# Loads of a streamed matrix cut into quarter-size DMAs that alternate between two partition quadrants

**Profile.** The page is one execution under the profiler, slowest core; times in us unless marked ns, Lnnn a source line. Parts: engine busy times, 40 slices in busy tenths (PEclk is TensorE's granted clock), DMA queues, the critical chain, the costliest instruction groups (busy, mean ns, idle before and its releaser), DMA issues.

```text
span 991.8 us, 8382 instructions
## 1 busy us (share of the span) xinstructions
PE 951.9 (96%) x2758; PEld 465.0 (47%) x2758; DVE 757.7 (76%) x1158; ACT 219.4 (22%) x813; POOL 177.7 (18%) x104
## 2 busy tenths in 40 slices
PE   3996999999999999999999999999979999999997
PEld 1442444444445455454554444444434444444477
DVE  2678999888987766777667777777778977887774
ACT  0536445566311011110111000000015111101112
POOL 1756667876200000000000000000003000000000
PEclk9997999999999999999999999999999999999999
DMA  9999999999999798888978999999975799999900
GB/s 236 330 323 327 288 298 310 302 288 275 300 337 327 259 297 252 272 265 267 307 247 269 307 305 301 307 302 319 293 238 170 250 347 318 293 296 276 306 11 22
DMA packets 155707, 273.73 MB, mean 276 GB/s; under 512 B 6000, under 2 KB 34704, under 8 KB 155664
## 3 DMA queue, kind: packets, MB, share of 16 engines
q1 hardware_dynamic: 79936, 137.34, 46.1%
q10 hardware_dynamic: 75328, 135.31, 43.8%
q0 software_dynamic: 400, 0.54, 0.2%
HBM read 271.07 MB, written 2.10 MB: 275 GB/s over the span
## 4 chain that ended last, share of the span: by engine, by line
PE 86%; ACTq 5%; DVE 4%; ACT 4%; DMA 1%; issue 1%; DVEq 0%
PE agg L912 77%; ACTq L260 3%; PE agg L879 3%; ACT projected L420 2%; PE y L978 2%; ACTq L284 1%; DMA raw<-in_adj 1%; DVE turned L671 1%; PE y_own L994 1%; PE y_own L947 1%; PE y L976 1%; ACT odd L467 1%; DVE clipped L690 0%; DVE degree L688 0%; PE own_turned L935 0%
## 5 line engine op out<-in xcount | busy, mean ns | idle before, releaser
L671 DVE STREAM_TRANSPOSE turned<-raw 128x1024 f32<-128x1024 f32 x496 | 604.2, 1235 | 184.7 <-PE agg L912 157.5
L912 PE MATMUL agg<-turned,odd 128*128 128x512 f32 x960 | 421.8, 594 | 2.1 <-ACT odd L522 1.1
L912 PEld LDWEIGHTS agg<-turned,odd 128*128 128x128 f32 x960 | 179.3, 191 | 212.2 <-issue 204.1
L912 PE MATMUL agg<-turned,even 128*128 128x512 f32 x512 | 231.4, 610 | 10.9 <-DMA even<-in_x 5.9
L912 PE MATMUL agg<-turned,projected 128*128 128x512 f32 x512 | 220.6, 592 | 0.0
L367 POOL TENSOR_TENSOR projected<-raw 128x1024 f32<-128x1024 f32 x64 | 148.7, 2362 | 76.0 <-ACT projected L420 47.7
L912 PEld LDWEIGHTS agg<-turned,even 128*128 128x128 f32 x512 | 98.2, 195 | 132.0 <-issue 111.4
L912 PEld LDWEIGHTS agg<-turned,projected 128*128 128x128 f32 x512 | 97.0, 190 | 120.5 <-issue 120.3
L420 ACT ACTIVATE projected<-projected 128x256 f32<-128x256 f32 x256 | 102.4, 403 | 21.3 <-issue 15.8
L408 POOL TENSOR_TENSOR even<-even,normed_t 128x512 f32<-128x512 f32 x7 | 8.9, 1265 | 500.3 <-ACT normed_t L509 500.3
L461 ACT ACTIVATE std<-var_eps 128x4 f32<-128x4 f32 x30 | 6.2, 205 | 245.5 <-DVE var_eps L737 245.5
(11 more groups left out here) (123 smaller groups left out, 332.9 us busy)
## 6 DMA issues: line engine op xcount, KB each, us to landing
raw<-in_adj SPq DMA_DIRECT2D x114, 1024.0 KB, 13.9
raw<-in_adj ACTq DMA_DIRECT2D x114, 1024.0 KB, 15.6
raw<-in_adj SPq DMA_DIRECT2D x20, 512.0 KB, 15.0
raw<-in_adj ACTq DMA_DIRECT2D x20, 512.0 KB, 15.7
raw<-in_adj SPq DMA_DIRECT2D x16, 256.0 KB, 9.0
raw<-in_adj ACTq DMA_DIRECT2D x16, 256.0 KB, 9.7
out<-even SPq DMA_DIRECT2D x28, 64.0 KB, 13.4
even<-in_x SPq DMA_DIRECT2D x8, 128.0 KB, 12.2
```

What stands on the lines that cost most here:

```text
L671: done = nc.vector.transpose(turned[:, p % TURNED_RING].rearrange("p b (g r) -> p g b r", g=GROUPS), squares)
L912: last = nc.tensor.matmul(agg[:, k % 2, :], operand, turned[:, p % TURNED_RING, b, :], start=n == 0 and b == 0, stop=n == PAIRS - 1 and b ...
```

**Starting point.**

| | before |
|---|---|
| median of 3 runs | 993.87 us (993.7 to 996.17) |
| profiled execution, own time | 993.62 us |
| its span | 991.8 us |
| TensorE (PE) matmul busy | 951.9 us (96%) |
| VectorE (DVE) busy | 757.7 us (76%) |
| ScalarE (ACT) busy | 219.4 us (22%) |
| DMA, mean over the span | 276 GB/s |
| adj loads of 1024 KB | 114 on each queue |
| adj loads of 512 KB / 256 KB | 20 / 16 on each queue |

**Task.**

```python
x = _layernorm(x + _L0_gnn_ref(x, adj, ...))   # (adj @ x + beta*x) / (rowsum(adj) + beta) @ kernel + bias
x = _layernorm(x + _L1_gnn_ref(x, adj, ...))   # relu([x, adj @ x] @ W.T + b)
x = _layernorm(x + _L2_gnn_ref(x, adj, ...))   # leaky(batchnorm(adj @ (x @ W) + b))
x = _layernorm(x + _L3_gnn_ref(x, adj, ...))   # x @ W_self + (adj @ x / clip(rowsum(adj), 1)) @ W_neigh
```

**Change tried.** A DMA of a whole slab holds 4 row groups of one quadrant in place of all 16, a DMA of a half slab 8 in place of 16. The DMAs of one queue go to its two quadrants by turns. A whole slab thus takes 8 DMAs on each queue in place of 2, a half slab 4 per half in place of 2; bytes, packets' length, the order of the slabs and the points at which loads are issued stay. The waits count the greater number of DMAs. The last chunk, which had 4 DMAs a quadrant already, has as many as before, by turns.

```diff
+HALF_SET, WHOLE_SET = 8, 4
...
-        def load_part(engine, i, q, h):
+        def load_rows(engine, i, quadrants, columns_read, size, first, loaded):
...
-            half = slice(HALF * h, HALF * (h + 1))
-            engine.dma_start(raw[lanes(q), i % RAW_RING, :, half], adj_slabs[a, s, slab_part(k, t), q][:, :, half],
-                             ).then_inc(slab_loaded[i % RAW_RING] if h else half_loaded[i], 16)
+            groups = slice(first, first + size)
+            for q in quadrants:
+                if k == LAST:
+                    rows = adj_by_block[a, s, t, q][:, first // size, :, columns_read]
+                else:
+                    rows = adj_slabs[a, s, slab_part(k, t), q][:, groups, columns_read]
+                engine.dma_start(raw[lanes(q), i % RAW_RING, groups, columns_read], rows).then_inc(loaded, 16)
+
+        def load_part(engine, i, quadrants, h, part):
+
+            load_rows(engine, i, quadrants, slice(HALF * h, HALF * (h + 1)), HALF_SET, HALF_SET * part,
+                      slab_loaded[i % RAW_RING] if h else half_loaded[i])
...
                 for h in range(2):
-                    for q in quadrants:
-                        load_part(engine, i, q, h)
+                    for part in range(GROUPS // HALF_SET):
+                        load_part(engine, i, quadrants, h, part)
...
-                for q in quadrants:
-                    if k == LAST:
...
-                    else:
-                        engine.dma_start(raw[lanes(q), i % RAW_RING, :, :], adj_slabs[a, s, t, q],
-                                         ).then_inc(slab_loaded[i % RAW_RING], 16)
+                for first in range(0, GROUPS, WHOLE_SET):
+                    load_rows(engine, i, quadrants, slice(0, WIDTH), WHOLE_SET, first, slab_loaded[i % RAW_RING])
+
+        def sets(i):
+
+            return GROUPS // (HALF_SET if i <= HALVED else WHOLE_SET)
...
-            engine.wait_ge(half_loaded[i], LOAD)
+            engine.wait_ge(half_loaded[i], LOAD * sets(i))
...
-            engine.wait_ge(slab_loaded[i % RAW_RING], LOAD * (i // RAW_RING + (BLOCK_SET if i // SLABS == LAST else 1)))
+            engine.wait_ge(slab_loaded[i % RAW_RING], LOAD * sum(map(sets, range(i % RAW_RING, i + 1, RAW_RING))))
...
-                        load_part(act, loading, 2 + f % 2, f // 2)
+                        load_part(act, loading, (2, 3), f // 2, f % 2)
```

More of the change, by code:

```diff
@@ L253, in free_slab @@
                 engine.wait_ge(rows_folded, FOLDS * (held + 1))
-        def load_part(engine, i, q, h):
+        def load_rows(engine, i, quadrants, columns_read, size, first, loaded):
             k, t = divmod(i, SLABS)
             a, s = divmod(k % CHUNKS, BLOCK_SET)
-            half = slice(HALF * h, HALF * (h + 1))
-            engine.dma_start(raw[lanes(q), i % RAW_RING, :, half], adj_slabs[a, s, slab_part(k, t), q][:, :, half],
-                             ).then_inc(slab_loaded[i % RAW_RING] if h else half_loaded[i], 16)
+            groups = slice(first, first + size)
[8 more added lines that the diff above has]
+                      slab_loaded[i % RAW_RING] if h else half_loaded[i])
         def load_slab(engine, i, quadrants):
             k, t = divmod(i, SLABS)
-            a, s = divmod(k % CHUNKS, BLOCK_SET)
             if i <= HALVED:
                 for h in range(2):
-                    for q in quadrants:
-                        load_part(engine, i, q, h)
+                    for part in range(GROUPS // HALF_SET):
+                        load_part(engine, i, quadrants, h, part)
                     if k == 0:
@@ L272, in load_slab @@
             else:
-                for q in quadrants:
-                    if k == LAST:
-                        for b in range(BLOCK_SET):
-                            engine.dma_start(raw[lanes(q), i % RAW_RING, QUADRANTS * b:QUADRANTS * (b + 1), :],
-                                             adj_by_block[a, s, t, q, :, b]).then_inc(slab_loaded[i % RAW_RING], 16)
-                    else:
-                        engine.dma_start(raw[lanes(q), i % RAW_RING, :, :], adj_slabs[a, s, t, q],
-                                         ).then_inc(slab_loaded[i % RAW_RING], 16)
+                for first in range(0, GROUPS, WHOLE_SET):
+                    load_rows(engine, i, quadrants, slice(0, WIDTH), WHOLE_SET, first, slab_loaded[i % RAW_RING])
+        def sets(i):
+            return GROUPS // (HALF_SET if i <= HALVED else WHOLE_SET)
         def load_x(engine, a, h, quadrants):
```

**Outcome.** The kernel now needs 2.9% more time.

The changed kernel takes 1023.07 us (1022.17 to 1026.03) against 994.12 us of the kernel before timed beside it: a ratio of 1.0286, 95% interval 1.0269 to 1.0303. It is slower by about 29 us. Its profiled execution took 1022.68 us with a span of 1020.8 us.

The account below looks back on a forecast made before the run. The prediction took TensorE to bound the kernel from about 100 us on. It summed 993.9 + 6 (start-up) + 4 (layer one) + 2 (batchnorm turn) - 3 (alternating loads) = 1002.9, forecast 1003 us, 8 times in 10 within 989 to 1013.

Parts of the forecast that it names:

- TensorE bounds the kernel from about 100 us on: Whole kernel after the start-up: TensorE busy for all of 110 to 160 us, so a faster load wins nothing.
- Eight issues take 4.8 us in place of 0.9: ScalarE's issuing per slab: about 3.9 us more, of which some 0.5 us hides behind work already handed to ScalarE.
- The start-up: TensorE's waits at 83 us (turn behind row degrees) and 94 us (copy of agg): 3 us lost at each, 6 in all.
- The rest of layer one: Copy of agg at 151.82 us: 3.4 us of delay exceeds perhaps 2 us of slack; about 4 us over six chunks.
- The batchnorm turn: At 746 us, where the load stands in ScalarE's chain: about 2 us lost.
- The other side: Early loads a tenth or more faster free ScalarE some 9 us sooner, ending near 987 us; faster by over 0.3%: 0.22.

**Why the prediction was right in direction and wrong in size.**

The main cause of the measured outcome (1023.07 us in place of 994.12, where 1003 us was forecast) is ScalarE's time to issue eight DMAs in place of two at its two loads per chunk of layer one. That layer's loop (copy of `agg`, TensorE's degree sums, `row_degrees`, VectorE's variance, normalizing, load, row sums, next copy) took 32.08 us round after the change, while TensorE's chunk takes 28.8 us; the excess came back from chunk to chunk. With ScalarE's whole slabs alone put back to two large DMAs the kernel took 994.41 us; with SyncE's alone put back it took 1020.93 us.

- *TensorE bounds the kernel from about 100 us on, and faster loads win nothing there.* Right for the kernel before. After the change it no longer holds in layer one, where TensorE waited for the copies of `agg` for 13.3 us in all from 100 us on. In layers two to four it holds, but for the entry to layer two and the batchnorm turn.
- *Eight issues take 4.8 us in place of 0.9.* Near: the eight took 4.25 us at the batchnorm turn.
- *The start-up costs 6 us, and the alternating loads give back 3.* The net was right: 2.7 us late at the product that had begun at 94.11 us. The halves fit in their sums: TensorE's first large product began at 14.96 us after the change and at 17.97 us before, so 3.0 us won, and 5.7 us were then lost on the way to that product. That the 6 us split into 3 and 3 was not so: the wait for the copy of `agg` grew from 2.85 to 7.76 us, the one for the turn behind the row degrees only from 4.82 to 5.44 us.
- *The rest of layer one: 3.4 us of delay against a slack of about 2 us, some 4 us over six chunks.* This is the step that failed: it measured 20.2 us. The place was right, and so, by an estimate, was the slack: with both loads large the loop's parts add up to 26.9 us, 1.9 us under TensorE's 28.8. The size was not, for three reasons:
  - An excess over the slack is not paid once or twice but from chunk to chunk, since the copy that comes late delays TensorE, its degree sums, and so the next copy; the prediction's own 1.4 us (3.4 less 2) would be 8.4 over six chunks.
  - The sum counted one load a chunk, the one ahead of the row sums, and had no term for the other, ahead of `row_degrees`, which takes from the same slack. With the load ahead of the row sums put back to large DMAs the kernel took 999.22 us; with the other put back instead, 1004.27 us. Over the six chunks TensorE lost 2.6 and 4.6 us in these two runs, 7.2 together, and 20.2 us with both loads cut: each cut alone about uses up the slack, and the second is then paid.
  - TensorE's waits cost more than their length: of the 20.2 us, 13.3 are waits for the copy, and 6.1 went into slower work behind the copies, at a granted clock down to 0.50 there.
- *The batchnorm turn: 2 us.* It measured 4.5 us: the eight issues put `std` back by 2.9 us, and the four multiplications behind it took 3.55 us in place of 1.96, at a granted clock of 0.55 in place of 1.00.
- The entry to layer two cost a further 1.7 us, for which the sum had no term: the twelve multiplications behind the last wait took 7.01 us in place of 5.32.
- *The other side: faster early loads win back more than the issues cost.* They came 3.0 us sooner, not 9, and the loop of layer one swallowed it.

That plain time on ScalarE costs TensorE time here was tried by itself: with every DMA as before and 2.61 us of copies added once per chunk, the kernel took 1004.62 us in place of 993.85 us. That is one place of the two; plain time at both was not tried, and how an excess of some 3 us per chunk divides between the two loads is an estimate from the parts of the loop.

The rival, that small transfers are slower in themselves, has no support: with SyncE's half of the loads still in 256 KB and ScalarE's whole slabs large the kernel was as fast as before, 994.41 against 994.77 us. The Trainium skill's page "DMA: Bandwidth & Descriptors", section "Measured (HBM→SBUF, 128 partitions, SWDGE, issued from GpSimd)", advises batches of 1 MiB or more, for DMAs that GpSimd issues. That run shows no loss by the smaller size on SyncE's queue, but in a kernel whose pace TensorE sets (waits of 5.8 us for the copies of `agg`, all in the start-up), so it does not test the rate.

**What to carry to other kernels.**

Count the DMAs that an engine with work of its own must issue, not only their bytes: on SyncE, which only issues and waits, they cost nothing that the run with ScalarE's loads large could show (994.41 against 994.77 us), while on ScalarE each was paid in dispatch time. Before pricing a delay, follow the chain from the delayed instruction until it comes back to itself; if it closes a loop whose length is near the period of the bounding engine, the excess over that period is paid again and again, and two delays that are each nearly harmless may add up to one that is not (2.6 and 4.6 us alone, 20.2 together). So compare the length of the loop with the period, and not single waits with their slack. Take that length from the parts of the loop where each step follows at once, since the distance between two passes can be as long in a loop that still has slack (29.17 us between two copies in the kernel before).

**What the runs showed of the hardware.**

- The time to issue hardly depends on the size of the DMA: in the changed kernel's trace an issue of 256 KB held ScalarE's queue for 0.454 us at the median, one of 1024 KB in the kernel before for 0.445 us. Four times as many DMAs of a quarter the size cost over four times the dispatch at the batchnorm turn (4.25 us for eight, 0.92 us for two).
- Each DMA brought small packets with it: cutting the loads made 724 DMAs more (1024 in place of 300), and the profile counts 11584 packets under 512 bytes more, 16 for each.
- Alternating the quadrants in the first half slabs brought TensorE's first large product sooner: it began at 14.74 to 15.37 us in the five traces of kernels with the turns and half slabs cut, and at 17.64 us with the same cuts and no turns, 17.97 us before. The mechanism was not looked into.
- TensorE's granted clock fell after some of its waits. In the stretch from 80 to 110 us, with waits of 5.44 and 7.76 us in it, it was 0.77 of 2.4 GHz on the mean (0.83 before). The eight small products after the wait of 7.76 us ran at 0.50, which is 1.2 GHz, and took 2.08 us, as they did after one of 3.01 us; after one of 1.35 us they ran at 1.00 and took 1.16 us. So a wait can cost more than its length.
